# Triangle multiplication: projections ordered by halves of the rows, and the products' first loads moved ahead of the last store's end

### Which function is being tuned?

```python
zn = _layer_norm(z, ln_in_w, ln_in_b)
a = sigmoid(zn @ w_ag + b_ag) * (zn @ w_ap + b_ap)
b = sigmoid(zn @ w_bg + b_bg) * (zn @ w_bp + b_bp)
p = einsum('bijc,bkjc->bikc', a, b) if outgoing else einsum('bjic,bjkc->bikc', a, b)
p = _layer_norm(p, ln_out_w, ln_out_b) @ w_z + b_z
g = sigmoid(zn @ w_g + b_g)
z = z + p * g
```

### What does the change do?

The projections take the rows by halves, and both halves of the contracted index within each. The two buffers for a and b are now the same memory as the two accumulators of the products. The semaphores that count the stores live through the whole kernel. SyncE no longer waits for the last stores at the end of the projections. The products' first eight loads of a and b are issued by ScalarE once all stores but the last one are through; the second quarter's loads wait for that one. The temporary weight tiles move from `p_acc[1]` to `y` and `gate`.

```diff
+AB_TOKENS = 64
+AB_STORED_AHEAD = 1
 # triangle_projections
-    x_v = x.rearrange("(s i) (t p) c -> t s p i c", i=XI, p=P) if outgoing else x.rearrange("(t p) (s i) c -> t s p i c", i=XI, p=P)
-    ab_v = ab.rearrange("t p h n (s i) c -> t h s p n (i c)", i=SI)
-    tokens_v = tokens[:].rearrange("p v t l -> p v (t l)")
+    x_v = (x.rearrange("(h s i) (t p) c -> h t s p i c", h=HALVES, i=XI, p=P) if outgoing
+           else x.rearrange("(t p) (h s i) c -> h t s p i c", h=HALVES, i=XI, p=P))
+    ab_v = ab.rearrange("t p h n (s i) c -> h t s p n (i c)", i=SI)
+    tokens_v = tokens[:].rearrange("p v h t l -> p v (h t l)")
...
-        ab_out = [sb(f"ab_out{i}", [P, NCB, SI, CB]) for i in range(2)]
+        ab_out = [acc[i][:].rearrange("p (n i) (s c) -> p n (i s) c", n=NCB, c=CB) for i in range(2)]
...
                 store(STORES - 1)
-                for buf in range(2):
-                    sp.wait_ge(ab_stored[buf], STORES // 2 * 2 * 16 + STORED_AHEAD)
 # triangle_product
-        p_acc = [sb(f"p_acc{i}", [P, P, D]) for i in range(2)]
+        p_acc = acc
...
-        w_raw, w_gain, bias, w_part, b_wide, b_mean = (p_acc[1][:, 2 * i:2 * i + 2, :] for i in range(6))
-        minus_mean = p_acc[1][:, 12, :]
+        w_raw, w_gain, bias, w_part, b_wide, b_mean = (m[:, 2 * i:2 * i + 2, :] for m in (y[0], y[1], gate[0]) for i in range(2))
+        minus_mean = gate[1][:, 0, :]
...
+        AB_STORED = stored_before + L * JT // AB_TOKENS // 2 * 2 * 16
...
             @block.sync
             def _(sp):
-                load_ab(0, 0, 0)
                 for i, (gain, offset, weight, add) in enumerate(((ln_w, ln_b, w_z, b_z), (in_ln_w, in_ln_b, w_g, b_g))):
                     ...
-                load_ab(0, 1, 1)
                 for buf in range(SLOTS):
                     load_x(0, buf, buf)
...
                         if last:
-                            load_ab(quarter + 1, buf, buf)
+                            if quarter == 0:
+                                sp.wait_ge(ab_stored[1], AB_STORED)
+                            load_ab(sp, quarter + 1, buf, buf)
...
             @block.scalar
             def _(act):
+                act.wait_ge(ab_stored[0], AB_STORED)
+                act.wait_ge(ab_stored[1], AB_STORED - 2 * 16)
+                for buf in range(2):
+                    load_ab(act, 0, buf, buf)
                 act.sem_inc(p_copied, P_AHEAD)
```

More of the change, by code:

```diff
@@ L467, in _, with triangle_projections @@
                 all_slots(pe, slot)
-def triangle_projections(nc, outgoing, x, ab, tokens, ln_w, ln_b, w_parts, b_parts):
+def triangle_projections(nc, outgoing, x, ab, tokens, acc, ab_stored, stored_before, ln_w, ln_b, w_parts, b_parts):
     L, T, D = x.shape
@@ L479, in triangle_projections @@
     HALVES, NCB, CB = ab.shape[2], ab.shape[3], ab.shape[5]
-    GI, XI, SI = 4, 32, 64
+    GI, XI, SI = 4, 32, AB_TOKENS
     G = L * JT // GI
@@ L522, in triangle_projections @@
         w_loaded, consts_set, w_gained, w_mm, w_set = (sem(n) for n in ("w_loaded", "consts_set", "w_gained", "w_mm", "w_set"))
-        x_loaded, ab_stored = ([sem(f"{n}{i}") for i in range(2)] for n in ("x_loaded", "ab_stored"))
+        x_loaded = [sem(f"x_loaded{i}") for i in range(2)]
         stats_set, mean_set, eps_set, rstd_set, scaled_set, shift_set, xn_set, zT_done, hi_set, lo_set, ab_done, sig_set, ab_set, tokens_set = (sem(n) for n in (
@@ L572, in all_slots @@
             return run
-        AB_AHEAD, STORED_AHEAD = GI, 1
+        AB_AHEAD = GI
         with nc.Block() as block:
@@ L581, in _ @@
             def _(sp):
-                PER_T = L // XI
+                PER_BLOCK, STORES_PER_BLOCK = P // XI, P // SI
                 def load(n):
                     for half in (slice(0, XI // 2), slice(XI // 2, XI)):
-                        sp.dma_start(x_in[n % 2][:, half, :], x_v[n // PER_T, n % PER_T, :, half]).then_inc(x_loaded[n % 2], 16)
+                        sp.dma_start(x_in[n % 2][:, half, :], x_v[n // PER_BLOCK // JT, n // PER_BLOCK % JT, n % PER_BLOCK, :, half]).then_inc(x_loaded[n % 2], 16)
                 def store(m):
                     sp.wait_ge(ab_set, (m + 1) * (GS * GI) + AB_AHEAD)
-                    t, at = m // (STORES // JT), m % (STORES // JT)
-                    per_half = STORES // JT // HALVES
+                    block_at, at = m // STORES_PER_BLOCK, m % STORES_PER_BLOCK
                     middle = NCB // 2
                     for part in (slice(0, middle), slice(middle, NCB)):
-                        sp.dma_start(ab_v[t, at // per_half, at % per_half, :, part],
+                        sp.dma_start(ab_v[block_at // JT, block_at % JT, at, :, part],
                                      ab_out[m % 2][:, part, :, :].rearrange("p n i c -> p n (i c)")).then_inc(ab_stored[m % 2], 16)
@@ L643, in _ @@
                 dve.sem_inc(ab_set, AB_AHEAD)
-                for buf in range(2):
-                    dve.sem_inc(ab_stored[buf], STORED_AHEAD)
+                if outgoing:
+                    for buf in range(2):
+                        dve.sem_inc(ab_stored[buf], AB_STORED_AHEAD)
                 def slot(s):
@@ L669, in slot @@
                         if s.ab_pos(0) == 0:
-                            dve.wait_ge(ab_stored[s.ab_buf(0)], s.ab_turn(0) * (16 * 2) + STORED_AHEAD)
+                            dve.wait_ge(ab_stored[s.ab_buf(0)], s.ab_turn(0) * (16 * 2) + stored_before)
                         gated(0)
@@ L772, in _, with triangle_product @@
                 all_slots(slot)(pe)
-def triangle_product(nc, outgoing, x, x_out, ab, tokens, ln_w, ln_b, w_z, b_z, in_ln_w, in_ln_b, w_g, b_g):
+def triangle_product(nc, outgoing, x, x_out, ab, tokens, acc, ab_stored, stored_before, ln_w, ln_b, w_z, b_z, in_ln_w, in_ln_b, w_g, b_g):
     L, T, D = x.shape
@@ L889, in of_token, with load_ab @@
         def of_token(v, place, k):
-            quarter, at = place[0], place[1] + (place[0] % HALVES * P + k)
-            row = tokens[:, v, quarter // HALVES]
+            quarter, at = place[0], place[1] + k
+            row = tokens[:, v, quarter % HALVES, quarter // HALVES]
             return row[:, at:at + 1] if isinstance(at, int) else row[:, bass.ds(at, 1)]
+        def load_ab(queue, quarter, block_at, buf):
+            ih, kh = quarter // HALVES, quarter % HALVES
+            for t in range(JT):
+                queue.dma_start(a_in[buf][:, t].rearrange("p q i c -> p (q i c)"), ab_v[block_at, ih, t]).then_inc(ab_loaded[buf], 16)
+                queue.dma_start(b_in[buf][:, t].rearrange("p q i c -> p (q i c)"), ab_v[block_at + NB, kh, t]).then_inc(ab_loaded[buf], 16)
         with nc.Block() as block:
@@ L898, in _ @@
             def _(sp):
[L899 to L903, removed]
                 def load_x(quarter, group, buf):
@@ L925, in slot @@
                         if last:
-                            load_ab(quarter + 1, buf, buf)
+                            if quarter == 0:
+                                sp.wait_ge(ab_stored[1], AB_STORED)
+                            load_ab(sp, quarter + 1, buf, buf)
                         else:
-                            load_ab(quarter, it * 2 + (buf + 2), buf)
+                            load_ab(sp, quarter, it * 2 + (buf + 2), buf)
                     if quarter > 0:
@@ L996, in _ @@
                     for v in range(2):
-                        last = nc.vector.tensor_copy(tokens[:, v], bank_g[v][:].rearrange("p (h k) -> p h k", h=HALVES))
+                        last = nc.vector.tensor_copy(tokens[:, v], bank_g[v][:].rearrange("p (t h k) -> p t h k", t=JT, h=HALVES))
                     last.then_inc(tokens_set, 1)
@@ L1126, in _ @@
                             for t in range(JT):
-                                last = nc.tensor.transpose(bank_g[v][:, (ih * JT + t) * P:(ih * JT + t + 1) * P], tokens[:, v, t, ih * P:(ih + 1) * P], ident[:])
+                                last = nc.tensor.transpose(bank_g[v][:, (t * HALVES + ih) * P:(t * HALVES + ih + 1) * P], tokens[:, v, ih, t, :], ident[:])
                     last.then_inc(tokens_turned, 1)
@@ L1192, in pair_stack @@
     ab = nc.dram_tensor("ab", (L // P, P, L // P, 2 * D // CI, P, CI), F32, kind="Internal").ap()
+    ab_stored = [nc.alloc_semaphore(f"ab_stored{i}") for i in range(2)]
     attention_layer(nc, x, x_at, at_ln_g, at_ln_b, w_qkv, b_qkv, w_proj, b_proj)
     for idx, (outgoing, src, dst) in enumerate(((True, x_at, x_mid), (False, x_mid, out))):
-        with nc.sbuf_tensor(f"tokens{idx}", [P, 2, L // P, L], F32) as tokens:
+        stored_before = AB_STORED_AHEAD + idx * (L * L // P // AB_TOKENS // 2 * 2 * 16)
+        with ExitStack() as ctx:
+            tokens = ctx.enter_context(nc.sbuf_tensor(f"tokens{idx}", [P, 2, L // P, L // P, P], F32))
+            acc = [ctx.enter_context(nc.sbuf_tensor(f"acc{idx}{i}", [P, P, D], F32)) for i in range(2)]
             nc.all_engine_barrier()
```

(4 more changed lines are left out.)

### What did one profiled run look like?

How to read it: one execution, slowest core, us unless ns; L and a number is a source line. 1 busy time by engine, 2 the same in 40 slices (tenths; PEclk the granted TensorE clock), 3 DMA queues, 4 the chain that set the end, 5 groups by cost and what they waited for, 6 DMA issues and landing times. The chain is left out here.

```text
span 4761.4 us, 117425 instructions
## 1 busy us (share of the span) xinstructions
PE 4270.9 (90%) x31264; PEld 3919.0 (82%) x31264; DVE 3297.9 (69%) x12005; ACT 3776.5 (79%) x8002; POOL 1487.8 (31%) x2612
## 2 busy tenths in 40 slices
PE   7999999999999999999899848999869995799997
PEld 6999999999999999998677748899758884798986
DVE  5666666666666666665889805778879993288888
ACT  6999999999999999998889815677659994377776
POOL 2111111111111111111444303445544441154455
PEclk8999999999999999999899969999989997899999
DMA  3344444444344444443577778899536777799973
GB/s 83 105 106 106 107 105 106 106 106 107 105 106 106 107 105 106 106 106 94 163 213 222 205 273 286 307 323 310 176 111 212 231 240 229 282 322 310 311 258 115
DMA packets 712274, 843.09 MB, mean 177 GB/s; under 512 B 65440, under 2 KB 560544, under 8 KB 708000
## 3 DMA queue, kind: packets, MB, share of 16 engines
q1 hardware_dynamic: 712096, 841.22, 57.5%
HBM read 471.87 MB, written 234.88 MB: 148 GB/s over the span
## 5 line engine op out<-in xcount | busy, mean ns | idle before, releaser
L242 DVE TENSOR_REDUCE at_row_max<-at_bank_s 128x2 f32<-128x512 f32 x1024 | 707.8, 691 | 692.4 <-PE at_bank_s L379 662.4
L404 PE MATMUL at_banks_o<-at_v_one,at_pT 128*128 128x99 f32 x8192 | 1070.8, 273 | 0.0
L404 PEld LDWEIGHTS at_banks_o<-at_v_one,at_pT 128*128 128x128 f32 x8192 | 1000.8, 192 | 1.1 <-ACT at_pT L319 0.2
L319 ACT ACTIVATE at_pT<-at_bank_sT 128x512 f32<-128x512 f32 x1024 | 615.0, 601 | 172.3 <-PE at_bank_sT L391 172.2
L332 ACT ACTIVATE at_packed<-at_parts 32x512 fp32r<-32x512 f32 x1024 | 643.7, 629 | 15.1
L211 POOL TENSOR_TENSOR at_x_bias<-at_x_res,at_proj_bias 128x256 f32<-128x256 f32 x256 | 186.9, 730 | 1314.9 <-DMA at_x_res<-in_x 1314.9
L391 PE MATMUL at_bank_sT<-at_packed 128*128 128x256 f32 x2048 | 520.7, 336 | 0.1
L379 PE MATMUL at_bank_s<-at_packed 96*128 96x256 f32 x2048 | 480.2, 316 | 8.9 <-DVE at_row_max L242 5.6
L325 ACT ACTIVATE at_packed<-at_bank_kq 32x256 fp32r<-32x256 f32 x1024 | 383.4, 374 | 17.4 <-PE at_bank_kq L415 2.1
L427 PE MATMUL at_bank_kq<-at_zT,at_w 128*128 128x256 f32 x1024 | 286.6, 403 | 90.7 <-ACT at_packed L325 87.7
L391 PEld LDWEIGHTS at_bank_sT<-at_packed 128*128 128x128 f32 x2048 | 330.5, 192 | 13.6 <-ACT at_packed L325 0.3
(11 more groups left out here) (200 smaller groups left out, 10734.0 us busy)
## 6 DMA issues: line engine op xcount, KB each, us to landing
at_packed<-at_parts SPq DMA_DIRECT2D x2048, 64.0 KB, 2.0
ab<-po_ab_out SPq DMA_DIRECT2D x16, 4096.0 KB, 23.5
to_a_in<-ab SPq DMA_DIRECT2D x128, 512.0 KB, 5.9
to_b_in<-ab SPq DMA_DIRECT2D x128, 512.0 KB, 6.9
ab<-pi_ab_out SPq DMA_DIRECT2D x16, 4096.0 KB, 23.3
ti_a_in<-ab SPq DMA_DIRECT2D x128, 512.0 KB, 5.7
ti_b_in<-ab SPq DMA_DIRECT2D x128, 512.0 KB, 6.6
at_x_in<-in_x SPq DMA_DIRECT2D x256, 128.0 KB, 2.2
```

What stands on the lines that cost most here:

```text
L242: nc.vector.tensor_reduce(row_max[s.buf(0)][:, :, h], bank_s[:].rearrange("p (t k) -> p t k", t=QT), AX_X, ALU.max).then_inc(row_max_set, 1)
L319: nc.scalar.activation(pT[s.buf(-1)][pair][:, t, :, :].rearrange("p h q -> p (h q)"), bank_sT[t][:], ACT.Exp, scale=SCALE).then_inc(p_set, 1)
L404: last = nc.tensor.matmul(banks_o[:, q, h * O_COLS:(h + 1) * O_COLS], pT[s.buf(-2)][h // 2][:, t, h % 2, q * P:(q + 1) * P], v_one[s.buf(- ...
```

### How fast was the old version?

| what | us |
|---|---|
| time, median of 3 runs | 4758.65 |
| lowest and highest run | 4755.83 to 4761.41 |
| the profiled execution, its own time | 4763.65 |
| its span in the profile | 4761.4 |
| TensorE (PE) busy | 4270.9 (90%) |
| ScalarE (ACT) busy | 3776.5 (79%) |
| VectorE (DVE) busy | 3297.9 (69%) |
| GpSimd (POOL) busy | 1487.8 (31%) |

### What was predicted before the run?

The prediction took store bytes, loads, weights and their preparation to bound each transition; it weighed no gain against 7 us a stage to 3 us, 6 in all: 4758.65 - 6 is 4753 us, range 4736 to 4763.

### What happened to the run time?

New time over old: 1.0018, so close to no change.

The kernel after takes 4768.42 us (median of 20 runs, 4761.26 to 4781.75) against 4760.86 us (20 runs, 4755.83 to 4766.13) of the kernel before: a ratio of 1.0018, with a 95% interval of 1.0011 to 1.0025. It is slower by 7.6 us by the medians. The profiled execution took 4775.44 us, its span is 4773.2 us; it is one of the longer ones.

A forecast was written before the change was run, and what follows sets the result against it.

The forecast's parts named there:

- What bounds the place: From triangle projections to products: no compute engine works; store bytes 28.9 of 46.2 us, the rest barrier, loads, weights, their preparation.
- The preparation: Before the first product of a triangle stage: preparing the output weights takes 4.45 us.
- The 45.6 us given for the incoming triangle: Second transition before the change: time from the last 8.39 MB store's issue to the first product, claimed as 45.6 us.
- 28.9 us for the store and 10.4 for the loads: At each transition: store and a, b loads share the engines, nearly all their bytes precede the weights, ending at 2768 us.
- some 2.5 us for the weights: After store and loads end at 2768 us: time for the weights, before 4.45 us of preparation; product at 2775.
- the forecast gain itself: Both transitions: two cases weighed to 3 us a stage, 6 us in all, from 4758.65 to 4753 us.
- The sum above: First case at the outgoing transition: store, loads, weights and preparation put the product at 2775 us, where it starts now.
- a second case: Loads queue behind the store's packets without delaying it; weights at about 2763, product 7 us earlier a stage, 14 in all.
- moving work to halves of the rows: In the projections: mapping them to halves moves no bytes and no instructions.
- The way that the prediction named for a slower kernel: Both transitions: packets hinder each other, store ends 5 us later, products start that much late, 4768 us; slower had 0.08.

### Why was the prediction wrong?

The prediction said 4753 us, 6 us faster, in a range of 4736 to 4763; the kernel takes 4768.42 us, 7.6 us more than before (4760.86 by the median of 20 runs; the 4758.65 from which the prediction started was that of three). The main cause of that outcome is that the first product waits for the output weights, whose loads stayed on SyncE behind the last store, and they now land later than before: from the last store's issue to the first product it takes 49.05 and 49.48 us instead of 46.20 and 46.05. In the outgoing triangle, taking the wait out brought the weights from 11.3 us behind the store's landing to 5.2 us behind it, a gain of 6.1 us; but the loads of a and b that ScalarE now issues beside the store made it land 39.4 us after its issue instead of 30.4, a loss of 9.0 us. When ScalarE loaded the weights too, ahead of a and b, these two fell to 35.8 us each and the kernel took 0.4% less than the one before (ratio 0.996, 0.9946 to 0.9974).

- What bounds the place was read rightly: but for some 2 us of transposes and the preparation of the weights no compute engine works in the transition, and the bytes of the store, then the weights and their preparation, fill it. The preparation was put at 4.45 us and took 4.42. The 45.6 us given for the incoming triangle count from the second part of its store; from the issue of the first it is 46.05.
- That the loads by ScalarE run beside the store and that all these bytes go ahead of the weights was right: 28.9 us for the store and 10.4 for the loads were to end 39.3 us after the issue, and the store landed at 2763.1 us, 39.4 us after 2723.65. That the two agree to 0.1 us is in part luck: alone the store takes 30.4 us to land and not 28.9, and in the kernel after it went at 348 GB/s in its last 8 us and not at 290, which by an estimate from these two rates saves 1.6 us. With a and b loaded by SyncE instead, SyncE was held up 9.7 us less and the first product started 43.68 us after the issue instead of 49.05, so the overtaking loads cost the store about their own time.
- The term of the sum that failed is "some 2.5 us for the weights", from the last byte of store and loads to the weights' landing. It took their loads to be in the queue already, ready to follow the store's last byte. But SyncE was held up for 23.33 us in issuing the first of them and issued the other seven only from 2760.72 to 2764.07; the last landed just before 2768.28, 5.2 us after the store. The 2.7 us missed, taken twice for the two triangles, are 5.4 of the 6.3 us by which the transitions grew.
- The other step that failed is the forecast gain itself. The sum above would have given no gain; the 6 us came from weighing in a second case, in which the loads queue up without delaying the store and the product starts 7 us earlier. The loads did delay it. Even with a and b issued by SyncE behind the store, where nothing overtakes it, the two transitions got shorter by only 2.5 us each, and the time (ratio 0.9994, 0.9979 to 1.0008) is not told apart from before.
- That moving work to halves of the rows costs nothing held as far as it was measured: with the halves and shared buffers alone the ratio is 1.0003 (0.9992 to 1.0015).
- The way that the prediction named for a slower kernel, that packets of loads and store hinder each other, gave the right time, 4768 us, by the wrong cause: it had the store end 5 us later than the bytes need, but the store landed within 0.1 us of what the bytes were put at. The engines moved 410 GB/s with both queues at work, more than the 290 of the store alone. That the time agrees is luck.

The rest, 1 to 2 us between the transitions' 6.3 and the measured 7.6 to 8.6, lies within the interval. The outgoing products took from 590.2 to 600.6 us in the profiled executions of six kernels in which they are the same, so single traces can't place it.

The Trainium skill, "DMA: Bandwidth & Descriptors", section "Issuing engines are not separate DMA queues", says that DMAs started by different engines run on the same 16 DMA engines and interleave. The traces agree: the loads issued by ScalarE pushed the landing of the last store's second part from 30.0 us after its issue to 39.0.

### What carries over to other kernels?

When a wait is taken out, look for the last of all inputs that the next work needs, however small: here 4 MB were brought forward, and 0.3 MB of weights that stayed behind the store decided. Small loads that gate a stage belong ahead of the large transfers, issued by an engine that isn't itself behind a large store; put them first, then the large loads. A second queue gave no more bandwidth to those who wait on the first one here, it took theirs.

### What did the runs show of the hardware?

- SyncE, having issued an 8.39 MB store of 512-byte pieces, was held up at its next DMA, even one of 0.5 KB, until 2.4 us (with the other queue's loads) or 4.4 us (without) before the store landed: 13.66 us when it drains alone and 23.33 us when another queue's 4.19 MB go beside it, on top of the 12.96 us of issuing the store.
- Two queues at work together got about the same number of packets, 590 and 601 in 6 us, and so very unequal bytes: 2.15 MB for the loads of a and b, 0.31 MB for the store with its 512-byte pieces. The 512 KB loads landed within 8.8 to 9.4 us by the median while the store went on. In the same way 64 KB of weights issued beside 4.19 MB on the other queue took 11.7 us to land, against 4.8 us behind 2.1 MB on one queue.
- Next to a store that is draining, issuing a small load took about 1.2 us on ScalarE, against mostly 0.43 to 0.48 us on SyncE once the store was through.
- The store alone ran at 290 GB/s, store and loads on two queues together at 410 GB/s. Once those loads were through, the rest of the store ran at 348 GB/s, in both triangles; no run shows why.
